# Computing the router's logits inside the second attention's pipeline

## The chip, the cores and the metric

The kernel runs on one core of one Trainium2 chip, in one launch. The metric is the device time of that core in microseconds. The kernel before took 1698.25 us (median of 3 runs, 1696.06 to 1698.65).

## The reference, cut to what matters

Two decoder layers act on x of 16 batches by 128 tokens by 256 columns. Each has a self attention, a cross-position part and a feed-forward part; the change concerns the feed-forward part of the first layer, which is itself an attention with a mixture of experts behind it. Only that is shown; `b`, `s` and `d` are 16, 128 and 256, and there are 8 experts.

```python
# q, k, v: src @ q_w, k_w, v_w in 16 heads of 16
scores = einsum('bhqd,bhkd->bhqk', q, k) / sqrt(hd)
scale = sigmoid(einsum('bhsd,hd->bhs', q, scale_w)) * 2.0
aw = softmax(scores * scale[..., None])
out = einsum('bhqk,bhkd->bhqd', aw, v).transpose(0, 2, 1, 3).reshape(b, s, d)
gate = sigmoid(out @ gate_w + gate_b)
attn = out * gate @ out_w
x = _ln(src + attn, n1_g, n1_b)
xr = x.reshape(-1, d)
logits = xr @ moe_gate_w + moe_gate_b          # 2048 tokens x 8 experts
top_v, top_i = top_k(logits, 2)
wts = softmax(top_v)
chosen = max(top_i)                            # one expert per token
outs = expert(xr)  # each: gelu(_ln(xr @ W1 + B1, G, Bt)) @ W2 + B2, times rsc, + xr
sel = outs[chosen]
moe = sel * sum(wts)
return _ln(x + moe, n2_g, n2_b)
```

## The kernel before

The kernel is written engine by engine with semaphores; the order of each engine's instructions is the order in which the code writes them, and a wait holds up everything behind it on its engine. The phases are blocks that follow each other: an attention, the first experts, the second attention (`attention(SCALED, ...)`, the one above), `routing`, `slots` (the routed experts), two more attentions and the last experts. A block begins only when all engines have ended the one before.

An attention works on one batch of 128 tokens at a time, tokens on the 128 partitions. It is a software pipeline of steps: in step b, four batches are in work, in four roles. `p` is batch b, whose rows are transposed and projected to q, k and v. `a` is batch b-1, whose q and k are transposed and whose scores are made. `c` is batch b-2, whose probabilities are transposed and multiplied with v. `l` is batch b-3, which gets its output projection, the residual sum and the normalisation. `attention_steps` (line 77) runs 19 steps for 16 batches, and each engine's `step` function writes the work of the roles interleaved.

In the second attention the role `l` is longer than elsewhere. TensorE transposes `att` and multiplies with `gatew` (line 449); VectorE adds the gate's bias (`gz`, line 625); ScalarE takes a tanh (`gth`, line 577); VectorE multiplies (`gated`, line 631); TensorE transposes `gated` (line 466) and multiplies with `wo` (line 484); VectorE takes the residual and the statistics, GpSimd the power for `rstd` (line 754), VectorE normalises (line 730), and GpSimd applies gain and bias and writes the result to `xo` (lines 757 and 760, semaphore `ln_done`). SyncE stores `xo` to the DRAM tensor `xr_dram` (line 381). The block ends when the stores have landed (line 397).

All of this shares eight PSUM banks. Bank 0 (`QKB`) takes the q and k products and the k transposes; bank 1 (`VB`) takes in turn the transposes of the batch's rows (its left half), the v product (left half) and the transposes of qhigh (whole); banks 4 and 5 take the scores.

`routing` (line 1038) then reads `xr_dram` back in four loads of four batches (`rows`, line 1076). TensorE transposes them in groups of four batches (line 1156), ScalarE copies the transposes to SBUF (line 1145), TensorE multiplies with `wlog` (line 1065) and VectorE adds the bias `blog` (line 1082). With all logits there, VectorE alone runs a chain of small instructions (lines 1093 to 1133), each of which waits for the one before: ranking, weights, and each token's place in the routed order (`posu`). At the block's start GpSimd copies `x2`, the attention's input of all batches, into the right half of `rows` (line 1167) and fills `meta` (lines 1168 and 1170). When `row_meta` is given by line 1133, GpSimd scatters the rows with 16 indirect DMAs (line 1175), and the block ends when they have landed. The experts' weights for `slots` are loaded during the second attention.

The functions that the diff touches follow.

Of the kernel before, what the change touches and what calls it, by code (L numbers as in the profile page):

```python
# [25 lines left out]
F32 = mybir.dt.float32  # L26
# [8 lines left out]
P = 128  # L35
# [41 lines left out]
def attention_steps(eng, stage, step):  # L77

    for b in range(NB + 3):
        step(*(at(stage, b - back) for back in range(4)))  # L80


def program(nc, t, out):
    ctx = ExitStack()
    with ctx:
# [134 lines left out]
        r_step = sem("r_step")  # L220
        r_exp = sem("r_exp")
# [103 lines left out]
        def attention(stage, kept, prefetch):  # L325
# [9 lines left out]
            xT = sb("xT", [P, KT + 1, P])  # L335

# [82 lines left out]
            def attention_pe(pe, stage):  # L419
# [5 lines left out]
                def step(p, a, c, l):  # L425
                    if a:
# [7 lines left out]
                        pe.wait_ge(high_kept, 2 * a.n + 2)  # L434
                        transposes(VB, heads(qhigh), NG, qkT_made)
# [49 lines left out]
                    if a:  # L485
                        scores(a, 2)
                    if p:
# [56 lines left out]
            def attention_act(act, stage):  # L544
# [7 lines left out]
                def step(p, a, c, l):  # L552
# [16 lines left out]
                    if p:  # L569
# [3 lines left out]
                        act.copy(xT[:, 0:n, :], VB[:, 0:n * P]).then_inc(xT_kept, 1)  # L573
                    if l and stage == SCALED:
# [33 lines left out]
            def attention_dve(dve, stage):  # L608
                def step(p, a, c, l):
# [130 lines left out]
            def attention_pool(pool, stage):  # L740
                def step(p, a, c, l):
# [13 lines left out]
                    if l and stage == SCALED:  # L755
# [3 lines left out]
                        wait(pool, x_stored[l.p], stored(l))  # L759
                        pool.tensor_tensor(xo[l.p][:], tmpb[:, D:2 * D], n1b[:], ALU.add).then_inc(ln_done, 1)  # L760

                for b in range(NB + 3):
                    step(*(at(stage, b - back) for back in range(4)))
# [274 lines left out]
        def routing(posu, meta, se, x2):  # L1038
# [6 lines left out]
            xinT = [sb(f"r_xinT_{i}", [P, KT, GB * P]) for i in range(2)]  # L1045
            lg = sb("lg", [P, NB, E])
# [13 lines left out]
            def logits(pe, g):  # L1060
                pe.wait_ge(r_xT_kept, (g + 1) * KT)
                wait(pe, r_logit_kept, g - 1)
                for b in range(GB):
                    for k in range(KT):
# [726 lines left out]
```

## Time and profile before

| what | value |
| --- | --- |
| median of the timed runs | 1698.25 us (1696.06 to 1698.65) |
| time of the profiled execution | 1690.62 us |
| its span | 1688.8 us |
| TensorE busy | 1491.5 us (88%) |
| VectorE busy | 1196.0 us (71%) |
| ScalarE busy | 788.0 us (47%) |
| GpSimd busy | 423.9 us (25%) |
| second attention, from its first q/k product's consumer to its last `xo` | 604.2 to 831.3 us |
| routing, from its first load to the first load of `slots` | 833.5 to 890.6 us |

The span runs from the first to the last instruction that the profiler saw. Times inside it are microseconds from its start. The engines are named PE (TensorE matmuls), PEld (its weight loads), DVE (VectorE), ACT (ScalarE), POOL (GpSimd) and SP (SyncE). An fp32 matmul shows as two records, an fp32 transpose as one. L1167 is line 1167 of the kernel. `<-` separates what is written from what is read; `[0.64 <-DVE att L695]` means that the engine was idle for 0.64 us until VectorE's instruction of line 695 had ended.

### The profile page before, as it was taken

What the parts mean: (1) busy time and instruction counts of PE and PEld (TensorE: products, weight loads), DVE (VectorE), ACT (ScalarE), POOL (GpSimd) and SP (SyncE); (2) the same over time, 40 slices, a digit from 0 to 9 for tenths busy, and PEclk for the clock granted to TensorE, in tenths of its full rate; (3) what the DMA queues carried; (4) which work ended last, traced back from release to release, by engine and by line L of the source; (5) the groups of instructions that cost most, each with busy time, mean ns of one, the idle gap of its engine ahead of it and who ended that gap; (6) DMA issues with size and microseconds to landing.
All of it is one profiled execution on the core that took longest, in us unless ns stands there. A gap on an engine that the chain in (4) does not pass through costs nothing. (4 is left out here: it accounts for less than half of the span.)

```text
span 1688.8 us, 30010 instructions
## 1 busy us (share of the span) xinstructions
PE 1491.5 (88%) x9760; PEld 1119.3 (66%) x9761; DVE 1196.0 (71%) x2551; ACT 788.0 (47%) x2075; POOL 423.9 (25%) x523
## 2 busy tenths in 40 slices
PE   6999989999999979999627886799996999779997
PEld 4666678998998946666424453466664677568886
DVE  4888864555455668888324776699995999767777
ACT  4677732122112157777303342567665777523332
POOL 2222131111010012233234776121111222260000
PEclk9999989999999989999758998899998999989999
DMA  5330010000010040000122120000003000000000
GB/s 174 121 117 15 1 51 26 25 12 26 11 37 0 0 199 11 11 10 10 63 96 56 57 67 26 17 20 26 20 17 123 20 20 16 1 1 1 13 14 25
DMA packets 37252, 65.81 MB, mean 39 GB/s; under 512 B 8068, under 2 KB 26501, under 8 KB 36364
## 3 DMA queue, kind: packets, MB, share of 16 engines
q1 hardware_dynamic: 33164, 51.82, 9.3%
q0 software_dynamic: 3968, 12.48, 2.0%
q8 instruction: 64, 1.05, 0.3%
q14 instruction: 56, 0.46, 0.1%
HBM read 45.54 MB, written 19.66 MB: 39 GB/s over the span
## 5 line engine op out<-in xcount | busy, mean ns | idle before, releaser
L549 ACT ACTIVATE probs<-bank,negmax 128x128 f32<-128x128 f32 x1024 | 288.3, 385 | 74.4 <-DVE negmax L707 74.2
L749 POOL TENSOR_TENSOR qlow<-qk,qhigh 128x512 fp32r<-128x512 f32 x64 | 82.1, 1282 | 533.4 <-ACT qhigh L593 533.4
L939 ACT ACTIVATE hid_high<-bank 128x512 fp32r<-128x512 f32 x128 | 76.6, 598 | 273.8 <-PE bank L894 273.8
L969 DVE SCALAR_TENSOR_TENSOR hid_low<-bank,hid_high 128x512 fp32r<-128x512 f32 x128 | 87.6, 689 | 140.2 <-ACT hid_high L939 137.6
L707 DVE TENSOR_REDUCE negmax<-bank 128x4 f32<-128x512 f32 x256 | 171.3, 683 | 16.5 <-PE bank L523 16.4
L703 DVE COPY probsT<-bank 128x512 f32<-128x512 f32 x256 | 169.7, 686 | 14.3 <-PE bank L422 12.5
L422 PE MATMUL bank<-ident,probs 128*128 128x128 f32 x1024 | 150.3, 280 | 0.0
L908 PE MATMUL bank<-wb_high,hid_high 128*128 128x256 f32 x512 | 144.4, 282 | 0.0
L910 PE MATMUL bank<-wb_high,hid_low 128*128 128x256 f32 x512 | 144.3, 282 | 0.0
L909 PE MATMUL bank<-wb_low,hid_high 128*128 128x256 f32 x512 | 144.1, 281 | 0.0
L522 PE MATMUL bank<-kdiag,qhT 128*128 128x512 f32 x256 | 129.9, 508 | 2.4 <-ACT probs L549 2.1
L422 PEld LDWEIGHTS bank<-ident,probs 128*128 128x128 f32 x1024 | 111.5, 141 | 25.4 <-issue 23.2
L538 PEld LDWEIGHTS bank<-probsT,v 128*32 128x32 f32 x2048 | 43.1, 108 | 90.0 <-issue 56.8
L538 PE MATMUL bank<-probsT,v 128*32 128x128 f32 x2048 | 99.3, 283 | 3.2 <-DVE probsT L703 1.2
L892 PE MATMUL bank<-xT_high,wa_high 128*128 128x512 f32 x256 | 101.3, 396 | 0.0
L523 PE MATMUL bank<-kdiag,qlT 128*128 128x512 f32 x256 | 101.1, 395 | 0.0
L893 PE MATMUL bank<-xT_low,wa_high 128*128 128x512 f32 x256 | 101.1, 395 | 0.0
L894 PE MATMUL bank<-xT_high,wa_low 128*128 128x512 f32 x256 | 101.0, 395 | 0.0
L477 PE MATMUL bank<-wqkv,xT 128*128 128x512 f32 x192 | 95.8, 624 | 4.3 <-ACT xT L573 4.3
L909 PEld LDWEIGHTS bank<-wb_low,hid_high 128*128 128x128 f32 x512 | 96.5, 189 | 1.3
L908 PEld LDWEIGHTS bank<-wb_high,hid_high 128*128 128x128 f32 x512 | 96.4, 188 | 1.3
L910 PEld LDWEIGHTS bank<-wb_high,hid_low 128*128 128x128 f32 x512 | 96.5, 188 | 0.0
(272 smaller groups left out, 3452.9 us busy)
## 6 DMA issues: line engine op xcount, KB each, us to landing
routed_dram<-fill POOLq DMA_DIRECT2D x1, 5934.0 KB, 21.0
t_row<-routed_dram SPq DMA_DIRECT2D x23, 258.0 KB
w_raw<-in_wa SPq DMA_DIRECT2D x8, 512.0 KB, 3.2
w_raw<-in_wb SPq DMA_DIRECT2D x8, 512.0 KB, 3.2
wa<-in_wa SPq DMA_DIRECT2D x1, 4096.0 KB, 12.2
wb<-in_wb SPq DMA_DIRECT2D x1, 4096.0 KB, 22.0
x<-x_dram SPq DMA_DIRECT2D x32, 128.0 KB, 2.1
wqkv<-in_wqkv SPq DMA_DIRECT2D x1, 2304.0 KB, 9.3
```

Of the source, the lines that this page charges most:

```text
L422: ins = pe.transpose(dst[:, k * P:(k + 1) * P], src_of(k), ident[:])
L522: pe.matmul(s[:], qhT[:, g, :], kdiag[:, g], start=stage != CAUSAL, stop=False)
L523: pe.matmul(s[:], qlT[:, g, :], kdiag[:, g], start=False, stop=True).then_inc(s_made, 1)
L538: ins = pe.matmul(OTB[HP * r:HP * (r + 1), g * P:(g + 1) * P], v[c.p][:, HG * g + r, :], probsT[g % 2][:, r, :], start=True, stop=True, sk ...
L549: ins = act.activation(probs[g][:, r, :], SB[g % 2][:, r * P:(r + 1) * P], ACT.Exp, bias=negmax[:, g, r:r + 1])
L703: dve.tensor_copy(probsT[g % 2][:].rearrange("p r q -> p (r q)"), PTB[g % 2][:]).then_inc(probsT_kept, 1)
L707: dve.tensor_reduce(negmax[:, g, :], SB[g % 2][:].rearrange("p (r k) -> p r k", r=HG), AX.X, ALU.max, negate=True).then_inc(max_kept, 1)
L892: pe.matmul(z[:], wah[u][:, k, w], xTh[:, k, cols(g)], start=k == 0, stop=False)
L893: pe.matmul(z[:], wah[u][:, k, w], xTl[:, k, cols(g)], start=False, stop=False)
L908: pe.matmul(o, hidh[i % 2][:, c, w], wbh[u][:, c, :], start=c == 0, stop=False)
L909: pe.matmul(o, hidh[i % 2][:, c, w], wbl[u][:, c, :], start=False, stop=False)
L910: ins = pe.matmul(o, hidl[i % 2][:, c, w], wbh[u][:, c, :], start=False, stop=c == HC - 1)
```

## The change

The attention gets a fifth role, `d`, for batch b-4, which acts in the second attention only; that attention now has 20 steps. For `d`, TensorE transposes `xo` into the right half of bank 1, just behind the gate's product and ahead of the transposes of `p`. ScalarE copies them to the new tile `xrT`, behind `xT` and ahead of the gate's tanh. TensorE multiplies `xrT` with `wlog` behind the third head group's scores and ahead of the v product. ScalarE copies the 8 logits of each token to `lg`, behind `oT` and ahead of v. Waits are added on TensorE for `ln_done`, `qT_kept`, `r_xT_kept` and `r_logit_kept`, on ScalarE for `r_xT_made`, `r_logit_made` and `qkv_made`, and on GpSimd for `r_xT_made` ahead of the instruction that writes `xo` again.

The routing no longer transposes or multiplies for the logits. VectorE adds the bias to all logits in one instruction and goes on to the ranking. The four loads of `rows` stay, since the scatter sends these rows; GpSimd now waits for them itself ahead of its first scatter.

```diff
...
 def attention_steps(eng, stage, step):
 
-    for b in range(NB + 3):
-        step(*(at(stage, b - back) for back in range(4)))
+    for b in range(NB + (4 if stage == SCALED else 3)):
+        step(*(at(stage, b - back) for back in range(5)))
...
@@ TensorE @@
                         transposes(QKB, heads(kparts), NG, qkT_made)
                         pe.wait_ge(v_kept, a.n + 1)
                         pe.wait_ge(high_kept, 2 * a.n + 2)
+                        if stage == SCALED:
+                            wait(pe, r_logit_kept, a.b - 3)
                         transposes(VB, heads(qhigh), NG, qkT_made)
...
                     if l and stage == SCALED:
                         product(l, gatew, gate_made)
+                    if d and stage == SCALED:
+                        pe.wait_ge(ln_done, d.n + 1)
+                        pe.wait_ge(qT_kept, 2 * min(d.n + 4, NB * SCALED + NB) - 1)
+                        wait(pe, r_logit_kept, d.b)
+                        transposes(VB[:, D:2 * D], lambda k: xo[d.p][:, k * P:(k + 1) * P], KT, r_xT_made)
                     if p:
...
                     if a:
                         scores(a, 2)
+                    if d and stage == SCALED:
+                        pe.wait_ge(r_xT_kept, d.b + 1)
+                        for k in range(KT):
+                            ins = pe.matmul(VB[:, D:D + E], xrT[:, k, :], wlog[:, k, :], start=k == 0, stop=k == KT - 1)
+                        ins.then_inc(r_logit_made, 1)
                     if p:
...
@@ ScalarE @@
                         act.copy(xT[:, 0:n, :], VB[:, 0:n * P]).then_inc(xT_kept, 1)
+                    if d and stage == SCALED:
+                        act.wait_ge(r_xT_made, d.b + 1)
+                        act.copy(xrT[:].rearrange("p k n -> p (k n)"), VB[:, D:2 * D]).then_inc(r_xT_kept, 1)
                     if l and stage == SCALED:
...
                         act.copy(oT[:], OTB[:]).then_inc(oT_kept, 1)
+                    if d and stage == SCALED:
+                        act.wait_ge(r_logit_made, d.b + 1)
+                        if p:
+                            act.wait_ge(qkv_made, 2 * p.n + 2)
+                        act.copy(lg[:, d.b, :], VB[:, D:D + E]).then_inc(r_logit_kept, 1)
...
@@ GpSimd @@
                         wait(pool, x_stored[l.p], stored(l))
+                        wait(pool, r_xT_made, l.b - 1)
                         pool.tensor_tensor(xo[l.p][:], tmpb[:, D:2 * D], n1b[:], ALU.add).then_inc(ln_done, 1)
...
@@ routing @@
                 def _(dve):
-                    for g in range(NGR):
-                        dve.wait_ge(r_logit_made, g + 1)
-                        dve.tensor_tensor(lg[:, g * GB:(g + 1) * GB, :], bank[4 + g % 2][:, 0:GB * E].rearrange("p (b e) -> p b e", b=GB),
-                                          blog[:].unsqueeze(1).broadcast_to([P, GB, E]), ALU.add).then_inc(r_logit_kept, 1)
-                    dve.wait_ge(r_logit_kept, NGR)
+                    dve.tensor_tensor(lgb[:], lg[:], blog[:].unsqueeze(1).broadcast_to([P, NB, E]), ALU.add).then_inc(r_biased, 1)
+                    dve.wait_ge(r_biased, 1)
...
-                    link(dve.tensor_reduce(v1[:], lg[:], AX.X, ALU.max))
-                    link(dve.tensor_tensor(eq[:], lg[:], over(v1), ALU.is_equal))
+                    link(dve.tensor_reduce(v1[:], lgb[:], AX.X, ALU.max))
+                    link(dve.tensor_tensor(eq[:], lgb[:], over(v1), ALU.is_equal))
...
                     pool.wait_ge(x2_copied, 1)
+                    for g in range(NGR):
+                        pool.wait_ge(r_loaded[g], 16)
                     pool.wait_ge(row_meta, 1)
```

TensorE in the middle of the second attention, from the gate's product to the q and k products, before (`kept` is the batch's input rows, `kdiag`, `qhT` and `qlT` make the scores, a number behind a name is its buffer and stage):

```order
L509 MATMUL bank3<-gatew,attT_1 128x256 x2
L422 MATMUL bank1<-ident,kept 128x128 x2
L522 MATMUL bank4<-kdiag_1,qhT_1 128x512
L523 MATMUL bank4<-kdiag_1,qlT_1 128x512
L522 MATMUL bank5<-kdiag_1,qhT_1 128x512
L523 MATMUL bank5<-kdiag_1,qlT_1 128x512
L538 MATMUL bank2<-probsT_0_1,v_0 32x128 x4
L422 MATMUL bank6<-ident,probs_2_1 128x128 x4
L422 MATMUL bank3<-ident,gated_1 128x128 x2
L477 MATMUL bank0<-wqkv,xT_1 128x512 x2
```

and now:

```order
L524 MATMUL bank3<-gatew,attT_1 128x256 x2
L425 MATMUL bank1<-ident,xo_0_1 128x128 x2
L425 MATMUL bank1<-ident,kept 128x128 x2
L537 MATMUL bank4<-kdiag_1,qhT_1 128x512
L538 MATMUL bank4<-kdiag_1,qlT_1 128x512
L537 MATMUL bank5<-kdiag_1,qhT_1 128x512
L538 MATMUL bank5<-kdiag_1,qlT_1 128x512
L553 MATMUL bank2<-probsT_0_1,v_0 32x128 x4
L425 MATMUL bank6<-ident,probs_2_1 128x128 x4
L425 MATMUL bank3<-ident,gated_1 128x128 x2
L487 MATMUL bank0<-wqkv,xT_1 128x512 x2
```

Two transposes of `xo` stand ahead of those of `kept`. Further on in the step, two products of 8 columns (bank 1 from `wlog` and `xrT`) stand ahead of the v product; nothing else has moved on TensorE.

ScalarE in the same step, from the copy of the transposed input rows to the v copy, before:

```order
L573 COPY xT_1<-bank1 128x256
L577 ACTIVATE gth_1<-gz_1 128x256
L549 ACTIVATE probs_0_1<-bank4,negmax_1 128x128 x4
L582 ACTIVATE attT_1<-bank3 128x256
L549 ACTIVATE probs_1_1<-bank5,negmax_1 128x128 x4
L588 ACTIVATE tanh_q_1<-lin_1 128x16
L592 CAST kparts_1<-qk_1 128x16x16
L593 CAST qhigh_1<-qk_1 128x512
L597 COPY oT_1<-bank2 128x512
L601 COPY v_1<-bank1 128x16x16
```

and now:

```order
L588 COPY xT_1<-bank1 128x256
L591 COPY xrT_1<-bank1 128x256
L595 ACTIVATE gth_1<-gz_1 128x256
L564 ACTIVATE probs_0_1<-bank4,negmax_1 128x128 x4
L600 ACTIVATE attT_1<-bank3 128x256
L564 ACTIVATE probs_1_1<-bank5,negmax_1 128x128 x4
L606 ACTIVATE tanh_q_1<-lin_1 128x16
L610 CAST kparts_1<-qk_1 128x16x16
L611 CAST qhigh_1<-qk_1 128x512
L615 COPY oT_1<-bank2 128x512
L620 COPY lg<-bank1 128x8
L624 COPY v_0<-bank1 128x16x16
```

The copy to `xrT` stands between `xT` and the tanh `gth`, and the copy to `lg` between `oT` and v.

VectorE at the start of the routing (the branches are the blocks' ends and beginnings), before:

```order
L1078 UNCONDITIONAL_BRANCH
L1082 TENSOR_TENSOR lg<-bank4,blog 128x32
L1082 TENSOR_TENSOR lg<-bank5,blog 128x32
L1082 TENSOR_TENSOR lg<-bank4,blog 128x32
L1082 TENSOR_TENSOR lg<-bank5,blog 128x32
L1093 TENSOR_REDUCE r_v1<-lg 128x16
L1094 TENSOR_TENSOR r_eq<-lg,r_v1 128x128
L1095 TENSOR_TENSOR r_cand<-r_eq,descend 128x128
L1096 TENSOR_REDUCE r_c1<-r_cand 128x16
```

and now:

```order
L1092 UNCONDITIONAL_BRANCH
L1094 TENSOR_TENSOR lgb<-lg,blog 128x128
L1104 TENSOR_REDUCE r_v1<-lgb 128x16
L1105 TENSOR_TENSOR r_eq<-lgb,r_v1 128x128
L1106 TENSOR_TENSOR r_cand<-r_eq,descend 128x128
L1107 TENSOR_REDUCE r_c1<-r_cand 128x16
```

Four additions, each of which took its logits from PSUM, have become one of which both inputs, `lg` and `blog`, lie in SBUF; the chain behind it is the same.

## Rows read from the trace of the kernel before

**Rows 1.** stretches: length, busy us of each engine, clock, DMA.

```profile
604.24:802.00 197.76, 184.86 (x1353) 128.60 (x1352) 171.03 (x362) 144.34 (x432) 56.17 (x69) 1.00 0.10 40
```

**Rows 2.** timeline, TensorE, one step: start, us, line, operation, [idle before].

```profile
708.70 0.44 PE L422 MATMUL bank<-ident,att 128*128 128x128 f32 x2 [0.64 <-DVE att L695]
...
711.15 0.38 PE L422 MATMUL bank<-ident,kept 128*128 128x128 f32 x2
...
713.24 0.38 PE L422 MATMUL bank<-ident,gated 128*128 128x128 f32 x2
713.46 1.88 PE L477 MATMUL bank<-wqkv,xT 128*128 128x512 f32 x4
...
719.75 0.65 PE L422 MATMUL bank<-ident,oT 128*128 128x128 f32 x4
...
721.91 0.44 PE L422 MATMUL bank<-ident,att 128*128 128x128 f32 x2 [0.64 <-DVE att L695]
```

**Rows 3.** timeline of VectorE, the same step.

```profile
715.38 0.42 DVE L645 TENSOR_TENSOR tmpa<-bank,scalew 128x256 f32<-128x256 f32 x1 [1.12 <-PE bank L477]
...
721.15 0.25 DVE L690 RECIPROCAL rden<-bank 128x16 f32<-128x16 f32 x1
```

**Rows 4.** timeline of ScalarE and GpSimd, the same step.

```profile
709.18 0.37 ACT L561 COPY attT<-bank 128x256 f32<-128x256 f32 x1 [0.34 <-PE bank L422]
...
711.57 0.37 ACT L573 COPY xT<-bank 128x256 f32<-128x256 f32 x1
712.10 0.42 ACT L577 ACTIVATE gth<-gz 128x256 f32<-128x256 f32 x1 [0.16 <-DVE gz L625]
...
709.86 0.73 POOL L760 TENSOR_TENSOR xo<-tmpb,n1b 128x256 f32<-128x256 f32 x1
```

**Rows 5.** timeline of the routing's logit products on TensorE.

```profile
841.41 1.85 PE L1065 MATMUL bank<-wlog,r_xinT 128*128 128x8 f32 x16
...
848.31 6.83 PE L1065 MATMUL bank<-wlog,r_xinT 128*128 128x8 f32 x32
```

**Rows 6.** timeline, the last `xo` of the second attention.

```profile
830.54 0.72 POOL L760 TENSOR_TENSOR xo<-tmpb,n1b 128x256 f32<-128x256 f32 x1
```

**Rows 7.** timeline, the routing from its first instruction.

```profile
833.48 2.96 SPq L1076 DMA_DIRECT2D rows<-xr_dram  x4
...
833.51 3.59 POOL L1167 COPY rows<-kept 128x4096 f32<-128x4096 f32 x1 [2.25 <-POOLq L787]
...
855.41 0.29 DVE L1093 TENSOR_REDUCE r_v<-lg 128x16 f32<-128x128 f32 x1
855.74 0.29 DVE L1094 TENSOR_TENSOR r_eq<-lg,r_v 128x128 f32<-128x128 f32 x1
...
864.68 0.20 DVE L1133 COPY rows<-meta 128x64 f32<-128x64 f32 x1
...
865.80 1.11 POOL L1175 DMA_INDIRECT routed_dram<-rows,posu  x1 [28.37 <-DVE rows L1133]
```

**Rows 8.** one line: the four loads of the rows.

```profile
L1076 SPq DMA_DIRECT2D rows<-xr_dram x4: 378/504/1425, 833.5 to 835.9; - x4
...
DMA to landing us min/median/max: 4.4/6.0/6.5
```

**Rows 9.** timeline, VectorE alone and beside GpSimd; then one line's ns min/median/max.

```profile
18.30 0.43 DVE L675 TENSOR_TENSOR kparts<-qk,kparts 128x256 fp32r<-128x256 f32 x1 [0.47 <-ACT kparts L592]
...
705.00 1.28 POOL L749 TENSOR_TENSOR qlow<-qk,qhigh 128x512 fp32r<-128x512 f32 x1 [6.93 <-ACT qhigh L593]
...
705.40 1.16 DVE L675 TENSOR_TENSOR kparts<-qk,kparts 128x256 fp32r<-128x256 f32 x1
...
965.58 0.94 POOL L1247 TENSOR_SCALAR t_xw<-t_row,t_w 128x256 f32<-128x256 f32 x1 [0.21 <-POOL t_w L1244]
...
965.69 0.64 DVE L1366 SCALAR_TENSOR_TENSOR t_w<-t_ng,t_rs,t_xpb 128x256 f32<-128x256 f32 x1
...
L1366 DVE SCALAR_TENSOR_TENSOR t_w<-t_ng,t_rs,t_xpb x23: 484/639/661, 908.6 to 1048.1; 128x256 f32<-128x256 f32 x23
```

More of the change, by code:

```diff
@@ L335, in attention @@
             xT = sb("xT", [P, KT + 1, P])
+            if stage == SCALED:
+                xrT = sb("xrT", [P, KT, P])
             qk = sb("qk", [P, 2, H, DK])
@@ L423, in transposes, with step @@
                     ins.then_inc(inc, 1)
-                def step(p, a, c, l):
+                def step(p, a, c, l, d):
                     if a:
@@ L608, in attention_dve, with step @@
             def attention_dve(dve, stage):
-                def step(p, a, c, l):
+                def step(p, a, c, l, d):
                     if a:
@@ L740, in attention_pool, with step @@
             def attention_pool(pool, stage):
-                def step(p, a, c, l):
+                def step(p, a, c, l, d):
                     if p:
@@ L759, in step @@
                         wait(pool, x_stored[l.p], stored(l))
+                        wait(pool, r_xT_made, l.b - 1)
                         pool.tensor_tensor(xo[l.p][:], tmpb[:, D:2 * D], n1b[:], ALU.add).then_inc(ln_done, 1)
                 for b in range(NB + 3):
-                    step(*(at(stage, b - back) for back in range(4)))
+                    step(*(at(stage, b - back) for back in range(5)))
                     if stage == CAUSAL and b == 4:
@@ L1035, in experts0, with routing @@
             scope.close()
-        def routing(posu, meta, se, x2):
+        def routing(posu, meta, se, x2, lg):
             scope = ExitStack()
@@ L1044, in routing @@
             rows = sb("rows", [P, NB, ROW])
-            xinT = [sb(f"r_xinT_{i}", [P, KT, GB * P]) for i in range(2)]
-            lg = sb("lg", [P, NB, E])
+            lgb = sb("lgb", [P, NB, E])
             def row(name, shape=(NB, E)):
@@ L1058, in routing @@
             over = lambda a: a[:].unsqueeze(2).broadcast_to([P, NB, E])
[L1060 to L1064, printed above, removed]
-                        ins = pe.matmul(bank[4 + g % 2][:, b * E:(b + 1) * E], xinT[g % 2][:, k, b * P:(b + 1) * P], wlog[:, k, :],
-                                        start=k == 0, stop=k == KT - 1)
-                ins.then_inc(r_logit_made, 1)
             down = descend[:].unsqueeze(1).broadcast_to([P, NB, E])
@@ L1140, in _ @@
                 def _(act):
-                    for g in range(NGR):
-                        for k in range(KT):
-                            act.wait_ge(r_xT_made, g * KT + k + 1)
-                            wait(act, r_logit_made, g - 1)
-                            act.copy(xinT[g % 2][:, k, :], bank[2 * (g % 2) + k][:]).then_inc(r_xT_kept, 1)
                     act.wait_ge(r_step, R_DIFF)
@@ L1150, in _ @@
                 def _(pe):
-                    for g in range(NGR):
-                        pe.wait_ge(r_loaded[g], 16)
-                        wait(pe, r_xT_kept, (g - 1) * KT)
-                        for k in range(KT):
-                            for b in range(GB):
-                                ins = pe.transpose(bank[2 * (g % 2) + k][:, b * P:(b + 1) * P], rows[:, g * GB + b, k * P:(k + 1) * P], ident[:])
-                            ins.then_inc(r_xT_made, 1)
-                        if g:
-                            logits(pe, g - 1)
-                    logits(pe, NGR - 1)
                     pe.wait_ge(r_step, R_ONEHOT)
@@ L1701, in program @@
                 se = scope.enter_context(nc.sbuf_tensor("se", [P, SLOTS], I32))
-                attention(SCALED, kept, [(wa[:], t["wa1"]), (wb[:], t["wb1"])])
-                routing(posu, meta, se, kept)
+                lg = scope.enter_context(nc.sbuf_tensor("lg", [P, NB, E], F32))
+                attention(SCALED, kept, [(wa[:], t["wa1"]), (wb[:], t["wb1"])], lg)
+                routing(posu, meta, se, kept, lg)
                 slots(se, wa, wb)
```

8 lines of the change are left out of this document (5 added, 3 removed).

## The prediction, made before the changed kernel ran

> **What bounds the kernel now.** I read the busy times by stretch first, then the timeline of one step engine by engine, then the timeline of the routing. In the second attention TensorE is busy 184.9 of 197.8 us at clock 1.00, VectorE 171.0, ScalarE 144.3 [rows 1]. Both leading engines are too full for either to be called the limit by its share, so I look for where each waits. TensorE is released by `att` at 708.70 and again at 721.91: a step is 13.21 us [rows 2]. In it TensorE waits once, 0.64 us, for VectorE's `att`; VectorE waits once, 1.12 us, for the q and k product [rows 2, 3]. So the step is one loop of two parts: TensorE from `att` to the end of the q and k product (708.70 to 715.34, 6.64 us), then VectorE from there to `att` (715.38 to 721.85). Work added to TensorE in the first part lengthens every step. In the second part TensorE runs beside VectorE and has some room.
>
> The routing is a plain chain. The block begins at 833.48 with the first load; the first ranking instruction starts at 855.41, after load, transposes, copies and products; the ranking and position chain ends with line 1133 at 864.68 + 0.20 = 864.88; the first scatter starts at 865.80 [rows 7]. From block start to scatter are 32.32 us. TensorE and ScalarE are not needed for anything else there, and behind the first scatter nothing changes.
>
> **The change, part by part.**
>
> *The routing.* The ranking no longer waits for load, transposes and products. If nothing held VectorE, it would start its one addition about 0.05 us after the block start and take 0.29 us (line 1094 before is a VectorE instruction of the same shape) with 0.03 us to the next; then the unchanged chain of 864.88 - 855.41 = 9.47 us [rows 7]. That ends 9.84 us after the block start, 21.56 us earlier than now (31.40).
>
> But GpSimd's copy of line 1167 runs from 833.51 to 837.10 [rows 7], until now over an idle VectorE. Rows 9 show what a VectorE instruction with both inputs in SBUF does beside GpSimd: line 675 takes 0.43 us alone, and 1.16 us when it starts at 705.40 under GpSimd's 705.00 to 706.28. It ends at 706.56, 0.28 us behind GpSimd's end, as if it had hardly moved until then. The addition of `lg` and `blog` has both inputs in SBUF, which the additions from PSUM did not have [the order shown above]. Held the same way, it ends at 837.10 + 0.28, the chain starts 3.93 us after the block start and ends at 13.40 us; the gain is 31.40 - 13.40 = 18.0 us. Should VectorE start first, its addition goes through, but the third instruction (`eq`, again two SBUF inputs) is held behind a copy that starts 0.3 us later: the same within 0.4 us.
>
> The Trainium skill (SBUF — State Buffer, section "Who interferes with whom") says so as a rule: a VectorE instruction with two SBUF inputs fully blocks behind a GpSimd instruction that reads SBUF. By that rule the routing gives 18.0 us; without it 21.6. The trace agrees for a GpSimd instruction of two inputs (0.43 against 1.16 us); beside one with a single input it is milder than the rule, as follows.
>
> The other end of that cost: line 1366 starts at 965.69 under a one-input GpSimd instruction of 965.58 to 966.52, takes 0.64 us and ends at 966.33, before it [rows 9]. Over its 23 runs that line took from 0.484 us up [rows 9]. So the overlap cost 0.16 us, a sixth of the 0.94 us; a sixth of 3.59 would be 0.6 us. The copy of line 1167 has one input too, but reads 4096 columns in 3.59 us, 1.14 a nanosecond, without a pause, whereas the 0.94 us are for 256 columns and so mostly not reading. By what matters, how densely GpSimd reads, the copy is nearer to the first row. I take 18.0, and keep 21.6 as the other end. GpSimd's two small writes to `meta` stay behind its copy, and the chain reads `meta` only behind the ranking: hidden.
>
> GpSimd now waits for the four loads. The last is issued at 835.9 and lands at most 6.5 us later, 8.9 us after the block start [rows 8], under 9.84 or 13.40. Hidden, with 0.9 us to spare in the worst case.
>
> *TensorE in a step.* The two transposes of `xo` stand in the first part of the loop. Two such transposes take 0.22 us (`gated`, 713.24 to 713.46 [rows 2]). Is `xo` there? It ends at 709.86 + 0.73 = 710.59 [rows 4], and TensorE gets to the place at 711.15 [rows 2]: yes, with 0.56 us to spare. Twelve steps (b = 4 to 15) have both `d` and `p`: 12 x 0.22 = 2.6 us.
>
> The two products of 8 columns stand in the second part. Each is two records; 16 records took 1.85 us when the clock was nearly full and 32 took 6.83 us at half clock [rows 5], so 0.12 and 0.21 us a record; four cost 0.46 us, or 0.85 us at half clock. The room: `oT`'s transposes end at 719.75 + 0.65 = 720.40 and VectorE reads them at 721.15 [rows 2, 3], 0.75 us; TensorE's wait for `att` is 0.64 us [rows 2]. So 0.46 us cost nothing while VectorE's part stays the longer. Behind these products are queued the v product, two weighted sums, the last scores and `oT`; all have that same room.
>
> *ScalarE in a step.* The copy to `xrT` is as large as that to `xT`, 0.37 us [rows 4]. The copy to `lg` is about 0.2 us. ScalarE's own room is 0.34 us ahead of `attT` and 0.16 us ahead of the tanh `gth` [rows 4]. With `oT` 0.46 us late and `lg` behind it, `attT` comes some 0.2 us late, `xrT` then pushes `gth` by about 0.2 us. `gth` is not on the loop by itself: VectorE's `gated`, behind the row maxima, also moves by the 0.22 us of the transposes. I put this at 0, at most 0.37 us a step.
>
> *The drain.* In the last three steps TensorE has no `p` work and the chain through role `l` is bare. Each step has up to 0.22 + 0.46 us of new TensorE work, part of it under VectorE's, and `gth` now stands behind transposes and `xrT` there. I take 0.5 us each, 1.5 us; 0 and 3 are the ends.
>
> *The end of the block.* `xo` of the last batch is ready at 830.54 + 0.72 = 831.26 [rows 6], and the next block starts 2.22 us later, held by the store's landing. The new last step runs beside it: transposes (2 x 0.22 us plus tail, about 0.7 at half clock), copy 0.37, products 0.85 plus tail (1.0), copy 0.2, hand-overs of 0.05: 2.4 us, then the blocks' hand-over of about 0.4 us. 2.8 against 2.22: 0.6 us.
>
> *Sum.* -18.0 + 2.6 + 1.5 + 0.6 = -13.3 us. Against the profiled execution's 1690.62 us that is 1677.3. The median of the timed runs is 7.6 us above that execution; taken from it, the prediction is 1698.25 - 13.3 = 1684.9 us.
>
> **The rivals.**
>
> *VectorE isn't held by GpSimd's copy.* For it: line 1366. Against: line 675, and the density of the copy's reads. -21.6 + 4.7 = -16.9, 1681.4 us (with the sixth, 0.6 us more).
>
> *The room in the second part is not there.* The products' 0.46 us come to lie on the loop, by ScalarE's late `oT` and `attT` rather than by TensorE itself. Against it: 0.64 and 0.75 us of room. For it: ScalarE's 0.34 and 0.16 us. Then 12 x 0.46 = 5.5 us more: 1690.4 us.
>
> *Slower than before: the logits' chain becomes part of the loop.* Each of its hand-overs would be waited for in turn, as TensorE waits in order: transposes 0.38, copy 0.37, products 0.46 + 0.1, copy 0.2, three hand-overs of 0.05, 1.66 us a step. Over 15 steps 24.9, with the end 25.5, against 18.0: +7.5, 1705.8 us. The place is TensorE's wait for `r_xT_kept` or for `ln_done`. It decides against the change from (18.0 - 0.6) / 15 = 1.16 us a step. Against it speaks the order: `xrT`'s reader on TensorE stands behind the q and k product (713.46, 1.88 us [rows 2]), and `ln_done` is there 0.56 us early. Halfway, at about 1.2 us a step, it would be no change.
>
> *The change doesn't do what it says*: the first scatter still waits for the loads. Their 8.9 us exclude it unless they slow to over 13.4; no row speaks for that.
>
> **How the numbers follow.** 0.50 for the forecast, 0.24 for the unheld VectorE, 0.16 for the missing room, 0.10 for the chain in the loop, half of it at about no change and half beyond. Within 0.2% is 3.4 us, about what a measurement of this kernel can tell from no change. The first three are all faster: faster 0.89, same 0.06, slower 0.05. The range: low, no hold and the drain and end at their low ends, -21.6 + 2.6 = -19.0, rounded up for its small chance to 1679; high, the missing room with the drain's upper end, 1690.4 + 1.5, 1692. The forecast's own range, with the drain's ends, is 1683 to 1687.
>
> **What would show it.** The addition `lgb` about 3.6 us or more behind the block's first load, or `eq` so, with a duration of several us: the hold. Its start to the scatter, some 14.3 us from the block start (10.8 unheld). Steps of 13.43 us, with VectorE's wait for the q and k product still about 1.1 us and TensorE's wait for `att` down from 0.64 to about 0.2. The next block's start 4.7 us later than 833.48. The prediction is wrong if steps exceed 13.7 us, if GpSimd's first scatter waits for a load rather than for line 1133's instruction, or if the blocks behind the routing change length.

## The result: faster by 1.25%, more than predicted

The changed kernel takes 1676.43 us (median of 4 runs, 1672.7 to 1680.05); the kernel before, run beside it, takes 1697.84 us (4 runs). The ratio is 0.9875, with a 95% interval of 0.9852 to 0.9898. The forecast was 1684.9 us, range 1679 to 1692. The direction was right; the gain is 21.4 us in this comparison. Over this and the later comparisons together, with 57 timed runs of the kernel before and 15 of the changed one, it is 19.1 us between the medians and 18.5 between the means. The forecast was 13.3.

The profiled execution of the changed kernel took 1676.31 us. From its page, the span and the busy times:

```profile
span 1674.5 us, 30031 instructions
...
PE 1484.1 (89%) x9738; PEld 1114.6 (67%) x9761; DVE 1200.7 (72%) x2548; ACT 787.5 (47%) x2099; POOL 423.7 (25%) x523
```

TensorE has 7.4 us less than the 1491.5 before, VectorE 4.7 us more than the 1196.0. The sums hardly tell what happened; the two places of the change do.

First a step of the second attention, TensorE's timeline of the changed kernel (start us, duration us, engine, line and operation, then idle time and releaser):

```profile
709.57 0.44 PE L425 MATMUL bank<-ident,att 128*128 128x128 f32 x2 [0.20 <-DVE att L718]
...
712.02 0.38 PE L425 MATMUL bank<-ident,xo 128*128 128x128 f32 x2
712.24 0.38 PE L425 MATMUL bank<-ident,kept 128*128 128x128 f32 x2
...
718.53 0.51 PE L500 MATMUL bank<-wlog,xrT 128*128 128x8 f32 x4
718.89 1.11 PE L507 MATMUL bank<-wqkv,xT 128*128 128x256 f32 x4
719.93 0.65 PE L553 MATMUL bank<-probsT,v 128*32 128x128 f32 x16
...
722.99 0.44 PE L425 MATMUL bank<-ident,att 128*128 128x128 f32 x2 [0.18 <-DVE att L718]
```

Set beside [rows 2], the step is 722.99 - 709.57 = 13.42 us instead of 13.21. The transposes of `xo` cost 712.24 - 712.02 = 0.22 us and aren't waited for. The logit products cost 718.89 - 718.53 = 0.36 us. The v product behind them takes 1.04 us up to the next start (719.93 - 718.89), where it took 0.96 before:

```profile
717.44 1.03 PE L492 MATMUL bank<-wqkv,xT 128*128 128x256 f32 x4
718.40 0.65 PE L538 MATMUL bank<-probsT,v 128*32 128x128 f32 x16
```

Together that is 0.44 us, and TensorE's wait for `att` has shrunk by as much, from 0.64 to 0.20 us: the products lie in room that was idle.

VectorE, the start of two steps:

```profile
703.03 0.42 DVE L668 TENSOR_TENSOR tmpa<-bank,scalew 128x256 f32<-128x256 f32 x1 [1.13 <-PE bank L487]
...
716.46 0.42 DVE L668 TENSOR_TENSOR tmpa<-bank,scalew 128x256 f32<-128x256 f32 x1 [1.12 <-PE bank L487]
```

Its wait for the q and k product is the same 1.12 us as in [rows 3]: the loop has the same two parts, and only TensorE's part grew. ScalarE in the same step:

```profile
712.66 0.37 ACT L588 COPY xT<-bank 128x256 f32<-128x256 f32 x1
712.92 0.38 ACT L591 COPY xrT<-bank 128x256 f32<-128x256 f32 x1
713.19 0.43 ACT L595 ACTIVATE gth<-gz 128x256 f32<-128x256 f32 x1
```

The copy `xrT` sits where ScalarE had 0.16 us of room ahead of `gth` [rows 4]; now `gth` follows without a wait, 0.53 us behind the start of `xT` as before, and the step didn't grow by it.

The second place is the end of the attention and the routing, all engines:

```profile
831.94 0.72 POOL L784 TENSOR_TENSOR xo<-tmpb,n1b 128x256 f32<-128x256 f32 x1
...
832.71 0.69 PE L425 MATMUL bank<-ident,xo 128*128 128x128 f32 x2 [3.83 <-POOL xo L784]
833.44 0.37 ACT L591 COPY xrT<-bank 128x256 f32<-128x256 f32 x1 [4.36 <-PE bank L425]
...
833.86 1.02 PE L500 MATMUL bank<-wlog,xrT 128*128 128x8 f32 x4 [0.46 <-ACT xrT L591]
834.92 0.17 ACT L620 COPY lg<-bank 128x8 f32<-128x8 f32 x1 [1.11 <-PE bank L500]
835.36 2.03 SPq L1090 DMA_DIRECT2D rows<-xr_dram  x4
835.38 3.59 POOL L1163 COPY rows<-kept 128x4096 f32<-128x4096 f32 x1 [2.73 <-POOLq L811]
835.39 3.73 DVE L1094 TENSOR_TENSOR lgb<-lg,blog 128x128 f32<-128x128 f32 x1 [4.34 <-PEq L811]
...
839.16 0.29 DVE L1104 TENSOR_REDUCE r_v<-lgb 128x16 f32<-128x128 f32 x1
...
848.42 0.19 DVE L1144 COPY rows<-meta 128x64 f32<-128x64 f32 x1
...
849.56 1.11 POOL L1173 DMA_INDIRECT routed_dram<-rows,posu  x1 [10.26 <-DVE rows L1144]
```

From the block's first load to the first scatter are 849.56 - 835.36 = 14.20 us; before it was 32.32 [rows 7]. The addition `lgb` lasts 3.73 us and ends 0.15 us behind GpSimd's copy: the hold. The scatter waits for line 1144, not for a load.

### The profile page after: what moved, and what is told of

Its sections match the earlier page's. It is cut to its first block and busy times, and to the rows that moved or that the text cites. A ratio compares the mean times of both kernels' runs of the same rounds, so it can differ in the third digit from the quotient of the medians.

```text
span 1674.5 us, 30031 instructions
## 1 busy us (share of the span) xinstructions
PE 1484.1 (89%) x9738; PEld 1114.6 (67%) x9761; DVE 1200.7 (72%) x2548; ACT 787.5 (47%) x2099; POOL 423.7 (25%) x523
## 5 line engine op out<-in xcount | busy, mean ns | idle before, releaser
L730 DVE TENSOR_REDUCE negmax<-bank 128x4 f32<-128x512 f32 x256 | 171.2, 683 | 19.5 <-PE bank L538 19.3
```

Source lines behind the costliest of these rows:

```text
L730: dve.tensor_reduce(negmax[:, g, :], SB[g % 2][:].rearrange("p (r k) -> p r k", r=HG), AX.X, ALU.max, negate=True).then_inc(max_kept, 1)
```

## The experiments

All of them ran in three groups, each with the kernel before on the same chip (medians 1694.12, 1697.9 and 1695.85 us; the first group ran on another chip than the other two). A ratio is always to the kernel before of the same group. The theory: the steps, the hold and the removed wait act as forecast, and what missed is how the profiled execution was carried over to the timed runs. The rivals: the removed work is worth more than its 18 us, the new role costs less than its 4.7, or something behind the routing gained.

**The two kernels again** (`b1_before_again`, `a1_after_again`; no edit).

> The kernel before, unchanged, profiled and timed once more. Open is whether the change is worth 21.4 us, as the timed medians say (1697.8 to 1676.4), or 14 to 15 us, as the two traces say (span 1688.8 to 1674.5). Theory A: the traced execution of the kernel before (1690.6) was a lucky one; then this profile has a span of 1694 to 1697 and a stage outside the second attention and the routing is 4 to 8 us longer than in the first trace. Theory B: the timed medians of the kernel before were unlucky; then this one's median is 1688 to 1693. Ratio to the kernel before 0.998 to 1.002 under both.

> The changed kernel, unchanged, profiled and timed once more, beside the kernel before. Theory A: median 20 to 22 us below the kernel before again. Theory B: 13 to 17 us below. In both, the trace again has steps of 13.43 us, the addition lgb held for 3.7 us, and 14.2 us from the routing's start to the first scatter.

The kernel before, as a candidate against itself: 1694.07 us, ratio 0.9999 (0.9983 to 1.0014). The changed one: 1677.15 us, 0.9902 (0.9884 to 0.9921). Neither theory of `b1_before_again` held: its span is 1687.9 us and not 1694 or more, and its median lies above 1693. The changed kernel is 17.0 us below the kernel before, the top of theory B's range. The timed runs of before lie from 1689.6 to 1700.0 in this group, but its profiled execution took 1689.71, at the low edge; that of the changed kernel took 1677.34, in its middle. And the removed work isn't constant. The row of busy time by stretch, from first load to first scatter (length; PE, PEld, DVE, ACT, POOL busy; granted clock; DMA share; GB/s), is in the profiled execution of before

```profile
833.48:865.80 32.32, 18.43 (x100) 18.04 (x100) 9.66 (x38) 4.80 (x9) 3.84 (x3) 0.55 0.20 66
...
1478.47:1528.27 49.80, 39.41 (x203) 34.05 (x204) 35.07 (x56) 13.61 (x21) 28.05 (x52) 0.85 0.00 1
```

and in that of `b1_before_again`

```profile
830.25:866.19 35.94, 21.55 (x100) 21.16 (x100) 9.65 (x38) 4.90 (x9) 3.85 (x3) 0.50 0.18 59
```

The same 100 matmul records took 3.1 us more, at clock 0.50 instead of 0.55 (1.00 is 2.4 GHz and 0.50 is 1.2 GHz; what lies between is the mean of a stretch with both). The stretch is 3.6 us longer; the other 0.5 us is the first load, which landed 4.9 us after its issue there and 4.4 us in the first trace [rows 8]. (The second row of before is used below.)

**One part alone: the pipeline** (`p1_pipeline_only`). The attention of the changed kernel with its role `d`, followed by the old routing, which computes its logits itself. The lines are against the kernel before; in the last one only a semaphore has another name.

```diff
-    for b in range(NB + 3):
+    for b in range(NB + (4 if stage == SCALED else 3)):
...
+                    if d and stage == SCALED:
+                        pe.wait_ge(ln_done, d.n + 1)
...
-                        wait(pe, r_xT_kept, (g - 1) * KT)
+                        wait(pe, q_xT_kept, (g - 1) * KT)
```

> The changed kernel's attention with its fifth role, but the routing of the kernel before, which loads, transposes and multiplies for the logits once more. It shows the cost of the role alone. My prediction's terms: 2.6 + 1.5 + 0.6 = 4.7 us over the kernel before. What the first trace of the changed kernel suggests: 3.5 us in the steps and -0.5 us in the drain, 3.0 us over the kernel before, since TensorE's clock stayed at full speed 8 us longer. If the added work gave more back (theory of a hidden gain in the attention), it is at or below the kernel before.

1696.74 us, ratio 1.0018 (1.0003 to 1.0034): the role costs 3.0 us (0.5 to 5.8), under the 4.7 that the sum had, which is inside the interval. This run alone doesn't tell the two apart.

**The other part alone: the routing** (`r1_routing_only`). The attention of before, and the new routing, which reads a constant: the logits are left out of this kernel's computation, so that its result is another and every token goes to one expert. The lines are against the changed kernel.

```diff
-    for b in range(NB + (4 if stage == SCALED else 3)):
+    for b in range(NB + 3):
...
+                if stage == SCALED:
+                    dve.memset(lg[:], 0.5)
```

> The attention of the kernel before (no fifth role) with the routing of the changed kernel: it begins with the one addition and the ranking. The logits are left out: lg is filled with a constant, so every token goes to one expert. It shows the routing's part alone. Theory of parts that add up: the role alone measured 2.6 us, the whole change 17.0 us, so this one is 19.6 us below the kernel before (about 0.9884). My prediction's term was 18.0. Rival, that the pieces help each other (the added work in the drain keeps TensorE's clock up): under 17 us. In the trace the first scatter starts 14.2 us after the routing's first load.

1676.04 us, ratio 0.988 (0.986 to 0.9901): 20.4 us gained (16.8 to 23.8). Its trace shows the same hold, and the same 847.69 - 833.48 = 14.21 us to the scatter:

```profile
833.51 3.59 POOL L1142 COPY rows<-kept 128x4096 f32<-128x4096 f32 x1 [2.24 <-POOLq L790]
833.52 3.73 DVE L1073 TENSOR_TENSOR lgb<-lg,blog 128x128 f32<-128x128 f32 x1 [3.85 <-PEq L790]
...
847.69 1.11 POOL L1152 DMA_INDIRECT routed_dram<-rows,posu  x1 [10.26 <-DVE rows L1123]
```

3.0 - 20.4 = -17.4 us is, within the intervals, the whole change. The two parts point at the routing as the one that was priced too small, but its interval holds the 18.0 us of the forecast, so these runs don't show it by themselves. Nor does the spread of the timed runs go with the old routing: it is 1689.6 to 1700.3 us in the 57 runs of the kernel before and still 1672.7 to 1680.1 in the 15 of the changed one.

**Taking the hold away** (`x1_copy_on_scalar`, and again `x5_copy_on_scalar_again`). The changed kernel with the copy of `x2` on ScalarE, which is idle there.

```diff
                 def _(act):
+                    act.copy(rows[:, :, D:2 * D], x2[:]).then_inc(x2_copied, 1)
...
                 def _(pool):
-                    pool.tensor_copy(rows[:, :, D:2 * D], x2[:]).then_inc(x2_copied, 1)
```

> The changed kernel with the copy of x2 into rows on ScalarE instead of GpSimd. Theory of the hold: VectorE's addition lgb takes 0.29 us instead of 3.73, the chain ends 9.9 us after the routing's start instead of 13.3, the first scatter starts 3.4 us earlier unless the row loads (last landing at most 8.9 us after the start in the trace before) are late: 3.4 us less than the changed kernel. Rival (the addition is slow for its first read of lg or of blog, not for GpSimd): lgb stays at 3.7 us and the time is unchanged.

```profile
836.27 3.60 ACT L1152 COPY rows<-kept 128x4096 f32<-128x4096 f32 x1 [0.28 <-PEq L811]
836.30 0.29 DVE L1094 TENSOR_TENSOR lgb<-lg,blog 128x128 f32<-128x128 f32 x1 [4.34 <-PEq L811]
...
836.62 0.29 DVE L1104 TENSOR_REDUCE r_v<-lgb 128x16 f32<-128x128 f32 x1
...
847.03 1.11 POOL L1173 DMA_INDIRECT routed_dram<-rows,posu  x1 [10.38 <-DVE rows L1144]
```

In the trace of `x1_copy_on_scalar` the addition takes 0.29 us beside a copy of the same size and the same duration, and the scatter comes 847.03 - 836.26 = 10.77 us after the first load, against 14.20: 3.43 us. So it was GpSimd that held VectorE. The Trainium skill (SBUF — State Buffer, section "Who interferes with whom") gives ScalarE ports of its own and lets VectorE and GpSimd share one pair; this trace agrees with 0.29 us beside ScalarE and 3.73 us beside GpSimd.

1674.29 us, ratio 0.9883 (0.9863 to 0.9902), and the second time 1672.74 us, 0.9865 (0.9848 to 0.9882). Over both, 1674.1 us against 1676.6 of the changed kernel: 2.6 us less. It is clearly faster than the kernel before; against the changed kernel it is ahead by 2.9 and 3.2 us in the medians of the two groups, with intervals that overlap in each.

> The changed kernel with the copy of x2 on ScalarE once more, beside the changed kernel. Theory of the hold: 3.4 us under the changed kernel (first measured: 2.9). Rival: the stretches at half clock behind it take the gain back in part, and the two are within 1.5 us.

The second trace of this version has the same 10.78 us to the scatter, and yet its profiled execution took 1677.34 us, no less than those of the changed kernel. It has 56.2 us in the stretch of the last experts that is looked at below, against 53.0 in the first: the gain is in the timed medians and in the routing's length, and one profiled execution needn't show it.

**Moving the transposes into the room** (`x3_later_transposes`). `x1_copy_on_scalar` with the transposes of `xo` behind the q and k product, where TensorE has room, and the copy `xrT` behind the second head group's exponentials.

```diff
-                    if d and stage == SCALED:
-                        ... transposes(VB[:, D:2 * D], ..., r_xT_made)
                     if p:
                         ... qkv_made
+                    if d and stage == SCALED:
+                        ... transposes(VB[:, D:2 * D], ..., r_xT_made)
```

> The changed kernel with the copy of x2 on ScalarE, and with the transposes of xo moved on TensorE from behind the gate's product to behind the q and k product, the copy to xrT to just ahead of tanh_q. Theory of the loop (TensorE from att to the q and k product, VectorE from there to att): the 0.22 us of the transposes leave the first part and use the 0.20 us of room left in the second, so a step is 13.22 to 13.25 us instead of 13.43, and the time is 2.3 to 2.6 us under the kernel with the copy on ScalarE (1674.3). Rival, that every added TensorE instruction lengthens the step, wherever it stands: 13.43 us and no difference.

1676.82 us, ratio 0.9882 (0.9863 to 0.99): no gain over `x1_copy_on_scalar`. Both expectations fail, since the step got longer. VectorE, two steps:

```profile
702.92 0.42 DVE L668 TENSOR_TENSOR tmpa<-bank,scalew 128x256 f32<-128x256 f32 x1 [1.25 <-PE bank L482]
...
716.41 0.42 DVE L668 TENSOR_TENSOR tmpa<-bank,scalew 128x256 f32<-128x256 f32 x1 [1.25 <-PE bank L482]
```

TensorE and then ScalarE in between:

```profile
709.45 0.44 PE L425 MATMUL bank<-ident,att 128*128 128x128 f32 x2
...
712.36 0.40 PE L538 MATMUL bank<-kdiag,qlT 128*128 128x512 f32 x1
712.76 0.50 PE L537 MATMUL bank<-kdiag,qhT 128*128 128x512 f32 x1
```

```profile
711.55 1.15 ACT L564 ACTIVATE probs<-bank,negmax 128x128 f32<-128x128 f32 x4
```

and what line 537 waited for in this trace from 640 to 800 us:

```profile
L537 PE MATMUL bank<-kdiag,qhT x47: 398/501/582, 644.9 to 799.0; 128*128 128x512 f32 x47
...
  ACT probs L564: 4.7, 11
```

The step is 716.41 - 702.92 = 13.49 us. TensorE no longer shows a wait for `att`, and the second pair of score products starts at 712.76, 0.40 us behind `qlT` of the first pair, where that distance was 0.22 us (712.69 to 712.91) in the changed kernel. ScalarE's exponentials, which clear the bank, end at 711.55 + 1.15 = 712.70, and the last row puts 11 waits down to them; in the changed kernel's trace line 537 has none for ScalarE. TensorE got earlier to the place and found ScalarE late. The 0.22 us were not to be had by this move: there is a second limit just behind the first.

**Is it the profiled execution?** (`b2_before_look`, `b3_before_look`; no edit.)

> The kernel before, one more trace. Its executions spread from 1689.4 to 1700.0 us, those of the changed kernel from 1672.7 to 1680.1. In the first trace the routing took 32.3 us from its first load to the first scatter, in the second 35.9, where TensorE's clock stayed at half speed through it. Theory: the routing's TensorE work is where the kernel before loses time by the clock, so each trace has 32.3 or 35.9 us there, mostly the latter in executions above 1692. Rival: the spread arises in the stages that the change leaves alone, and the routing's 35.9 were an exception.

> The kernel before, one more trace, for the same question: 32.3 or 35.9 us in the routing by the theory, with the clock at half speed through all of it where it is 35.9.

1688.83 and 1689.59 us, with 32.9 us in the routing of both. That is near the shorter of the two expected lengths and not equal to it, and no trace was caught of an execution above 1692 us, so whether those have the long routing stays unseen. Four profiled executions of before (with the first and `b1_before_again`) took 1688.8 to 1690.6 us, while the median of its 57 timed runs is 1695.7 and only four of these are as low as 1690.6. The three of the changed kernel took 1675.9 to 1677.3 at a median of 1676.6. So in spans, profiled against profiled, the gain is 1687.9 - 1674.7 = 13.2 us, and in timed runs 19.

**A mere shift** (`d1_delay`, `d2_delay`, with `a2_after_again` beside them). The kernel before, with one or two extra clearings of `kdiag` ahead of the last attention, work that nothing needs.

```diff
+                if stage == CROSS:
+                    for i in range(2):
+                        dve.memset(kdiag[:].bitcast(F32).rearrange("p g r k -> p (g r k)"), 0.0).then_inc(late, 1)
+                        dve.wait_ge(late, i + 1)
```

> The kernel before with one more VectorE memset (1.8 us) at the start of the last attention, which every engine waits for; all else is the same. Four traces of the kernel before have 49.8 us from the first silu of the last stage to the eleventh, all traces of other kernels 52.4 to 55.8 us for the same code, with the half-clock stretches in it longer by 3.4 or 6.8 us. Theory: how long the clock stays at half speed there depends on when the stage comes, so a shift alone moves the trace from 49.8 to 52 to 56 us there, and the span by 1.8 plus 2.6 to 6 us. Rival: it stays 49.8 us, and the span grows by 1.8 us. The timed median, in which such stretches are mixed, grows by about 1.8 us under the theory.

> As d1_delay with two more memsets (3.5 us). Theory: 49.8, 52.4 or 55.8 us in that stretch, not the same in the two delayed kernels and the kernel before; rival: 49.8 us in both. Timed median about 3.5 us over the kernel before.

> The changed kernel unchanged, a third time, in one call with the kernel before and the version with the copy on ScalarE. If the timed medians, not the traces, tell the change's worth, the difference to the kernel before is 17 to 21 us again (ratio 0.9875 to 0.990); by my sum it would be 13.3 (0.9921).

1693.75 us, ratio 0.999 (0.9976 to 1.0005); 1697.68 us, 1.0008 (0.9993 to 1.0023); and 1675.9 us, 0.9886 (0.9869 to 0.9903). The timed expectation of `d1_delay`, about 1.8 us more, wasn't met: its median is 2.1 us below the kernel before; that of `d2_delay` is 1.8 us above, where 3.5 were expected, and both intervals include no change. `a2_after_again` is 20.0 us below, as the timed medians had said. Of these the trace of `d2_delay` says most. Its row of the routing, and that of a stretch of the last experts between the same two instructions as the second row of before above:

```profile
831.10:861.72 30.62, 15.29 (x100) 14.90 (x100) 9.64 (x38) 4.68 (x9) 3.85 (x4) 0.61 0.21 69
1476.38:1532.18 55.80, 40.23 (x203) 34.81 (x204) 38.02 (x56) 13.58 (x20) 27.46 (x52) 0.80 0.00 1
```

and the changed kernel's:

```profile
835.36:849.56 14.20, 1.22 (x4) 0.92 (x4) 12.61 (x35) 0.22 (x1) 3.84 (x3) 0.50 0.46 148
1461.25:1514.25 53.00, 40.83 (x203) 35.39 (x204) 36.95 (x56) 13.63 (x21) 28.01 (x52) 0.81 0.00 1
```

In code that no edit touches, the stretch of the last experts is 49.8 us long in all four traces of before (clock 0.85), 53.0, 55.8 and 52.7 in the three of the changed kernel (0.81, 0.80, 0.82), 50.6 with one extra clearing and 55.8 with two. So `d1_delay` stays near the old value, against its theory, and `d2_delay` goes to the long one, with nothing changed but the clearings. It isn't the time at which the stretch begins that decides: blocks ahead of it were shorter in that trace, and it begins at 1476.3 us, while `b2_before_look` has it at 1476.7 with 49.8 us. One trace of each stands behind this, and what does decide stays open.

| traced execution | attention | first load to its landing | load to scatter | clock there | last experts' stretch | span |
| --- | --- | --- | --- | --- | --- | --- |
| before | 235.4 | 4.4 | 32.3 | 0.55 | 49.8 | 1688.8 |
| `b1_before_again` | 233.6 | 4.9 | 35.9 | 0.50 | 49.8 | 1687.9 |
| `b2_before_look` | 235.0 | 5.0 | 32.9 | 0.55 | 49.8 | 1687.0 |
| `b3_before_look` | 234.9 | 5.0 | 32.9 | 0.55 | 49.8 | 1687.8 |
| `d1_delay` | 235.0 | 5.0 | 32.9 | 0.55 | 50.6 | 1689.0 |
| `d2_delay` | 234.9 | 5.9 | 30.6 | 0.61 | 55.8 | 1692.7 |
| `p1_pipeline_only` | 239.2 | 3.9 | 31.8 | 0.55 | 52.4 | 1694.4 |
| changed | 238.4 | 3.9 | 14.2 | 0.50 | 53.0 | 1674.5 |
| `a1_after_again` | 237.8 | 3.9 | 14.2 | 0.50 | 55.8 | 1675.5 |
| `a2_after_again` | 237.8 | 3.9 | 14.2 | 0.50 | 52.7 | 1674.0 |

"Attention" is from VectorE's clearing of `kdiag` at the start of the second attention to the routing's first load. The seven upper rows have the old routing, the three lower ones the new.

## Why the prediction missed, step by step

*The steps: right.* 13.42 us against 13.43 forecast. From the first `tmpa` of the attention to the last there are 190.49 us before and 193.08 in `a2_after_again`: 2.6 us, as the sum had. The traces of the changed kernel and of `a1_after_again` have 193.95 and 193.55; the difference lies in the very first step alone, which took 9.62 and 9.21 us instead of 8.73, at a mean clock of 0.79 and 0.81 instead of 0.90, and no `d` is at work in it. The room on TensorE held: with 0.44 us the logit products cost about the 0.46 forecast, and the wait for `att` went down to the 0.2 us forecast. ScalarE's room held as well, so the rival of the missing room (1690.4) and that of the chain in the loop (1705.8) are out: TensorE waits neither for `xo` nor for `xrT` in a step. `x3_later_transposes` shows how near ScalarE's limit was all the same: a few tenths.

*The drain and the end of the block: too high.* Forecast 1.5 + 0.6 us. The chain at the end runs as forecast: `xo` ends at 832.66, the next block starts 2.70 us later, against 2.22 [rows 6, 7] and a forecast 2.8; that is 0.5 us. The drain, from the last `tmpa` to the end of the last `xo`, hangs on when TensorE's clock falls to 1.2 GHz in it, which the forecast didn't consider. Where it falls some 10 us ahead of that end, the drain takes 36.6, 36.3 and 36.1 us in the traces of before and 37.4, 37.3 and 37.5 us in `p1_pipeline_only` and the two with the copy on ScalarE. Where it falls 3.6 to 5.0 us ahead, it takes 34.9 us in `b1_before_again` and 35.6, 35.8 and 35.9 us in the three of the changed kernel. At like clock the role costs about 0.9 us in the drain, and 2.6 + 0.9 + 0.5 = 4.0 us in all where 4.7 were forecast. The traces of the changed kernel pay less, 238.0 - 234.7 = 3.3 us on the mean of the table, since their clock fell later.

*The hold: right.* The addition takes 3.73 us, and the scatter comes 14.20 us after the block start, against 14.3 forecast. `x1_copy_on_scalar` takes the hold away and lands on 10.77, the unheld sum (10.8). The rival of the unheld VectorE said 1681.4 us, nearer to the 1676.4 measured than the forecast was, but its mechanism isn't there.

*The four loads: right,* hidden behind the ranking.

*The term "-18.0" of the routing: failed in size.* It has a new length, which was right, and an old one, 32.32 us, which was read from one execution as if it were fixed. Seven traces of the same routing code have 30.6 to 35.9 us (table). Two things make up the differences. One is the first load, which lands 3.9 to 5.9 us after its issue. The other is TensorE's clock: from that landing to the scatter there are 31.0 us at clock 0.50, 27.9 us in each of the five traces at 0.55, and 24.8 us at 0.61, for the same 100 matmul records. [Rows 5] held the warning, with 16 records in 1.85 us and 32 in 6.83: part of the block happened to run at full clock, and I priced that luck as a property. On the mean of the four traces of before the term is 14.2 - 33.5 = -19.3; with the clock at half speed throughout, as in `b1_before_again`, it is 14.2 - 35.9 = -21.7.

*The step "taken from the median": failed, and it is the largest.* The forecast took the 7.6 us between the profiled execution of before and its timed median over to the changed kernel. Without it the sum gives 1677.3 us, 0.9 above the measured time; with it the forecast is 8.5 us above. The changed kernel has no such gap (1676.31 profiled, 1676.43 timed; 1677.34 and 1677.15, 1675.9 and 1675.9 in its two other groups). Profiled against profiled the change gives -13.2 us in span, against the forecast sum of -13.3; but that agreement is luck, of a sum whose terms were not right. Up to the first load of `slots`, from the clearing of `kdiag`, the traces give 293.2 against 276.7 us, -16.5; the last experts' stretch gives 4.0 us back (53.8 against 49.8 on the mean); the rest is spread over other stretches. I had said that the prediction would be wrong if the blocks behind the routing changed length. In the traces, one did.

*What is shown and what is argued.* Shown: the gap between profiled and timed doesn't carry over from one kernel to another. The timed median is above the profiled execution by 7.6 us in the first group of before and 4.4 in `b1_before_again`, by 2.9 and 3.1 in the two delays, 0.5 in `p1_pipeline_only`, 0.1 in `r1_routing_only`, 0.0 and 1.6 in `x1_copy_on_scalar` and `x3_later_transposes`, and it is 4.6 us below it in `x5_copy_on_scalar_again`. Shown too: the last experts' stretch is always at its short value in the traces of before, and two clearings alone were enough for a trace with the long one (`d2_delay`); the old routing's length goes with the clock. Over 53 timed runs of before, the time rises by 0.29 us for each us at half clock that its mean clock implies, with a correlation of 0.72, so about half of their spread goes with it. Argued: that timed executions of before pay in the last experts' stretch, and in the routing, what its profiled ones did not. For it speaks that the largest gaps belong to the kernel whose traces have the short stretch, and the one clearly negative gap to the trace with the longest, 56.2 us. Against it speaks `d2_delay`, with a stretch of 55.8 us and a gap of 3.1 all the same. The old routing's TensorE work is not the cause by itself, since `p1_pipeline_only` has that work and a gap of 0.5 us. No timed execution has a trace, so where the 5 to 6 us lie in them stays open. The range missed by the same step: its low end, 1679, was the timed median less 19.0 us, from bounds on the hold and the drain, and neither the median's distance from the profiled execution nor the clock had a bound in it.

## What to carry to other kernels

Before a removed stretch of TensorE work is priced from a profile, its granted clock is read: where it is between the two levels, the stretch has a price at either, and both belong in the range. A gap between the profiled execution and the timed median belongs to that kernel and not to the next one; it is the size of an uncertainty to be kept and not an offset to be added. And a long copy on GpSimd is best kept away from VectorE instructions with two inputs in SBUF when ScalarE stands idle, as `x1_copy_on_scalar` shows with 3.4 us in the trace and 2.6 us in the timed runs.

## What the hardware showed beyond what was expected

- In the old routing of the first trace the clock rose to 2.4 GHz at 841.4 us and fell back to 1.2 GHz at 844.8 us, while TensorE was busy without a gap and was issuing products of 8 columns (16 records from 844.02 to 846.57 us). 16 such records took 1.85 us before the fall; 32 took 6.83 us behind it [rows 5]. The two rows on either side of the fall, TensorE busy in all of both:

```profile
844.00:844.80 0.80, 0.80 (x10) 0.80 (x8) 0.00 (x0) 0.80 (x2) 0.00 (x0) 1.00 0.00 0
846.00:848.00 2.00, 2.00 (x11) 2.00 (x11) 0.19 (x1) 0.29 (x1) 0.00 (x0) 0.50 0.00 0
```

- Identical code at the kernel's end took 49.8 to 56.2 us in traces, at granted clocks of 0.85 to 0.79, and with two clearings of a tile some 200 us ahead of it as the only edit it took 55.8 instead of 49.8.
- In four traces, those of the changed kernel and of `r1_routing_only`, GpSimd's copy and VectorE's addition started within 0.01 us of each other, the copy first each time, and each time VectorE was the one held and ended 0.14 to 0.15 us behind GpSimd.
